# A four-layer graph network: pairs of 256 edges and a node tile, with a tensor product on aligned chunks

### What does this kernel compute?

```python
h = x0 @ W; out = segment_sum(h[src], dst)          # layers 0 to 2, each with its own scaling
...
h = silu(edge_scalars @ fc_w1 / sqrt(8)) * 1.679    # layer 3
w = h @ fc_w2 / sqrt(64)                            # w_a, w_b, w_c, w_d, 64 columns each
xg0, xg1 = y0[edge_src], y1[edge_src]               # 64 and 64 x 3
mid0 = w_a * xg0 * ea0
mid1 = w_b * einsum('euc,ec->eu', xg1, ea1) * INV_SQRT3
mid2 = (w_c * xg0)[:, :, None] * ea1[:, None, :]
mid3 = (w_d * ea0)[:, :, None] * xg1
agg = segment_sum(concat(mid0, mid1, mid2, mid3), edge_dst)      # 512 columns
```

### What was edited?

A pair is now (256 edges, tile): 391 duos of two aligned chunks give 440 pairs in place of 832. In the aggregations the two one-hot products of a pair gather in one bank, and VectorE adds the bank once. The tensor product uses the same pairs, the same gather indices, the same ring of 16 chunks and the one-hots that the third aggregation made and stored, so the separate windows with their tables, loads and stores go. In it the first 128 edges of a pair have their dot and outer products written out, by VectorE and ScalarE, as eight blocks that one product of 512 columns sums; the other 128 are done as before. GpSimd relays the landing of two chunks through one semaphore, and four engines read slots, landings, rows and tiles from tables eight at a time.

```diff
 T = N // P
 Q = 128
 WIN = 128
-WPI = 16
-WINDOWS = -(-((E + T * (WIN - 1)) // WIN) // WPI) * WPI
-STEPS = WINDOWS // WPI
+SPAN = 2 * WIN
 CHUNKS = -(-E // WIN)
-PAIRS = WINDOWS
+DUOS = CHUNKS // 2
+WPI = 8
+PAIRS = -(-(DUOS + T - 1) // WPI) * WPI
+STEPS = PAIRS // WPI
 LOADS_C = 8
 WC = -(-CHUNKS // LOADS_C)
 RING_C = 16
+RING_D = RING_C // 2
 PER_C = 4
 COUNT_BITS = 1023
 GROUPS_C = -(-CHUNKS // PER_C)
 GATES = GROUPS_C - RING_C // PER_C
+GATE_LOAD = 16
...
-GROUPS_W = 8
-WG = WINDOWS // GROUPS_W
+GROUPS_W = 4
+WG = PAIRS // GROUPS_W
...
@@ -714,20 +660,11 @@
                     pool.indirect_dma_start(
                         out=got_p[g][:, :], out_offset=None, in_=net.edges[:, :],
                         in_offset=bass.IndirectOffsetOnAxis(ap=net.first_edge_p[:, g:g + 1], axis=0)).then_inc(s_got_p, 16)
-                for g in range(GROUPS_W):
-                    pool.indirect_dma_start(
-                        out=got_w[g][:, :], out_offset=None, in_=net.edges[:, :],
-                        in_offset=bass.IndirectOffsetOnAxis(ap=net.first_edge[:, g:g + 1], axis=0)).then_inc(s_got_w, 16)
 
             @block.sync
             def _(sp):
                 sp.dma_start(got_c[:, :, :], net.edges[0:WC * LOADS_C * WIN, :].rearrange(
                     "(g l e) k -> l g (e k)", g=LOADS_C, l=WC)).then_inc(s_chunk, 16)
-                sp.wait_ge(s_all, 2)
-                sp.dma_start(net.src_w[:, :], all_src[:, :]).then_inc(s_kept, 16)
-                sp.wait_ge(s_all, 4)
-                sp.dma_start(net.dst_w[:, :], all_dst[:, :]).then_inc(s_kept, 16)
-                sp.wait_ge(s_kept, 32)
 
             @block.vector
             def _(dve):
...
-                def match(p):
-                    dve.tensor_scalar(hot[p % HOTS][:, :], net.iota_i[:, 0:HOT_W], net.dst_p[:, p:p + 1], None,
+                def match(n):
+                    if kept_hots is not None and n % BLOCK == 0 and n >= KEPT * BLOCK:
+                        dve.wait_ge(s_stored[n // BLOCK % KEPT], 16 * (n // BLOCK // KEPT))
+                    dve.tensor_scalar(hot(n), net.iota_i[:, 0:HOT_W], net.dst_p[:, n % 2, n // 2:n // 2 + 1], None,
                                       ALU.is_equal).then_inc(s_hot, 1)
-
-                def match_window(w):
-                    if w % BLOCK == 0 and w >= KEPT * BLOCK:
-                        dve.wait_ge(s_stored[w // BLOCK % KEPT], 16 * (w // BLOCK // KEPT))
-                    dve.tensor_scalar(window_hots[w // BLOCK % KEPT][:, w % BLOCK, :], net.iota_i[:, 0:HOT_W],
-                                      dst_w[:, w:w + 1], None, ALU.is_equal).then_inc(s_window, 1)
 
                 def add(i, w, tile):
...
-                        ahead = WPI * i + w + HOT_AHEAD
+                        ahead = WPI * i + w + PAIR_AHEAD
                         if ahead < PAIRS:
-                            match(ahead)
-                            if kept_hots is not None:
-                                match_window(ahead)
-                        if w == 13 and tile and root and to_x:
+                            match(2 * ahead)
...
+                        p = WPI * i + w
+                        pe.wait_ge(s_hot, 2 * p + 2)
+                        pe.wait_ge(s_add, p + 1)
                         pe.wait_ge(s_landed, landed[w] & COUNT_BITS)
-                        pe.matmul(net.bank[w % BANKS][0:P, 0:sums], hot[w % HOTS][:, 0:P], node_row(msg, slots[w]),
-                                  start=True, stop=True).then_inc(s_sum, 1)
-                        if w == 7 and tile and root:
+                        duo = msg[:, ds(slots[w], 1), :, :].rearrange("p a h d -> p (a h) d")
+                        for h in (0, 1):
+                            mm = pe.matmul(net.bank[w % BANKS][0:P, 0:sums], hot(2 * p + h)[:, 0:P], duo[:, h, :],
+                                           start=(h == 0), stop=(h == 1))
+                        mm.then_inc(s_sum, 1)
...
-                    sp.dma_start(dst_w, net.dst_w[:, :]).then_inc(s_dst, 16)
                 for c in range(CHUNKS):
                     sp.wait_ge(s_msg[c % RING_C], 16 * (c // RING_C) + 16)
-                    sp.sem_inc(s_landed, 1)
+                    if c % 2:
+                        sp.sem_inc(s_landed, 1)
                     g = (c + 10) // PER_C
                     if (c + 10) % PER_C == 0 and RING_C // PER_C <= g < GROUPS_C:
                         k = g - RING_C // PER_C
...
@@ -1911,127 +1834,183 @@
 
 BL = 8
 
-def tensor_product_edges(net, table, kept_hots, src_w):

+def tensor_product_edges(net, table, kept_hots):

     acc = net.acc_view(2 * D)
-    R, RW, RM, RB = 12, 6, 3, 4
+    RW, RE, RM, RB, LAG = 3, 3, 2, 4, 3
     with net.phase("tp") as ph:
-        src = [ph.sb(f"src{r}", [Q, D]) for r in range(R)]
-        weight = [ph.sb(f"weight{r}", [Q, ROW]) for r in range(RW)]
-        idx = [ph.sb(f"idx{r}", [Q, WPI], I32) for r in (0, 1)]
-        hot = [ph.sb(f"hot{r}", [Q, BLOCK, HOT_W]) for r in range(RB)]
+        src = ph.sb("src", [Q, RING_D, 2, 4, MUL])
+        weight = [ph.sb(f"weight{r}", [Q, 2, ROW]) for r in range(RW)]
+        hot = [ph.sb(f"hot{r}", [Q, 2, HOT_W]) for r in range(RB)]
         hots = [ph.sb(f"hots{r}", [Q, 3, P]) for r in range(RM)]
-        msg = [ph.sb(f"msg{r}", [Q, BL, MUL]) for r in range(RM)]
-        s_idx, s_src, s_idle = ph.sem("idx"), [ph.sem(f"src{r}") for r in range(R)], ph.sem("idle")
+        whole = [ph.sb(f"whole{r}", [Q, BL + 1, MUL]) for r in range(RE)]
+        parts = [ph.sb(f"parts{r}", [Q, BL, MUL]) for r in range(RM)]
+        s_src, s_idle = [ph.sem(f"src{r}") for r in range(RING_C)], ph.sem("idle")
         s_weight = [ph.sem(f"weight{r}") for r in range(RW)]
         s_hot = [ph.sem(f"hot{r}") for r in range(RB)]
-        s_hots, s_msg, s_sum, s_add = ph.sem("hots"), ph.sem("msg"), ph.sem("sum"), ph.sem("add")
+        s_landed, s_free = ph.sem("landed"), ph.sem("free")
+        s_dot, s_dot1, s_dot2, s_seven, s_spread = (ph.sem("dot"), ph.sem("dot1"), ph.sem("dot2"), ph.sem("seven"),
+                                                    ph.sem("spread"))
+        s_hots, s_whole, s_parts, s_sum, s_add = (ph.sem("hots"), ph.sem("whole"), ph.sem("parts"), ph.sem("sum"), ph.sem("add"))
         banks = net.bank
+
+        def batch(eng, values, p, row, most, least=0):
+
+            if p % WPI == 0:
+                loaded = load_values(eng, row[:, p:p + WPI], most, least=least)
+                values.update((p + k, value) for k, value in enumerate(loaded))
+            return values.pop(p)
+
+        def duo(slot, h):
+            return src[:, ds(slot, 1), h, :, :].rearrange("p a b n -> p (a b) n")
+
+        def scalar(p, h, c):
+            return weight[p % RW][:, h, 4 * MUL + c:4 * MUL + c + 1]
 
         with ph.block() as block:
             @block.sync
             def _(sp):
-                def load_hots(g):
-                    if g >= RB:
-                        sp.wait_ge(s_sum, BLOCK * (g - RB + 1))
-                    sp.dma_start(hot[g % RB][:, :, :].rearrange("p b n -> p (b n)"), kept_hots[g]).then_inc(s_hot[g % RB], 16)
-
-                load_hots(0)
-                for w in range(WINDOWS):
-                    if w % BLOCK == 0 and w + BLOCK < WINDOWS:
-                        load_hots(w // BLOCK + 1)
-                    if w % WPI == 0:
-                        first_edges = load_values(sp, net.win_tab[0:1, WINDOWS + w:WINDOWS + w + WPI], E)
-                    if w >= RW:
-                        sp.wait_ge(s_msg, w - RW + 1)
-                        sp.wait_ge(s_hots, w - RW + 1)
-                    sp.dma_start(weight[w % RW][:, :],
-                                 net.edge_rows[ds(first_edges[w % WPI], WIN), :]).then_inc(s_weight[w % RW], 16)
+                rows = {}
+                for p in range(PAIRS):
+                    if p >= RB:
+                        sp.wait_ge(s_sum, p - RB + 1)
+                    sp.dma_start(hot[p % RB][:, :, :].rearrange("p b n -> p (b n)"),
+                                 kept_hots[p // 2, :, p % 2 * 2 * HOT_W:(p % 2 + 1) * 2 * HOT_W]).then_inc(s_hot[p % RB], 16)
+                    first = batch(sp, rows, p, net.row_of_pair, (DUOS - 1) * SPAN)
+                    if p >= RW:
+                        sp.wait_ge(s_parts, p - RW + 1)
+                        sp.wait_ge(s_hots, p - RW + 1)
+                        sp.wait_ge(s_spread, p - RW + 1)
+                    sp.dma_start(weight[p % RW][:, :, :], net.edge_rows[ds(first, SPAN), :].rearrange(
+                        "(h q) k -> q h k", q=Q)).then_inc(s_weight[p % RW], 16)
 
             @block.gpsimd
             def _(pool):
-                for w in range(WINDOWS):
-                    if w % WPI == 0:
-                        pool.wait_ge(s_idx, w // WPI + 1)
-                        carry_wait(pool, s_idle)
-                    if w % BLOCK == 0 and w >= R:
-                        pool.wait_ge(s_msg, w - R + BLOCK)
+                def relay(d):
```

(182 more changed lines are left out.)

217 lines of the change are left out of this document (70 added, 147 removed).

### What does the profiler show before the change?

How to read it: one execution, slowest core, us unless ns; L and a number is a source line. 1 busy time by engine, 2 the same in 40 slices (tenths; PEclk the granted TensorE clock), 3 DMA queues, 4 the chain that set the end, 5 groups by cost and what they waited for, 6 DMA issues and landing times. The chain is left out here.

```text
span 5580.2 us, 103605 instructions
## 1 busy us (share of the span) xinstructions
PE 4528.8 (81%) x22630; PEld 3554.6 (64%) x22630; DVE 3627.5 (65%) x11469; ACT 1944.2 (35%) x5997; POOL 3600.2 (65%) x3935
## 2 busy tenths in 40 slices
PE   4677788878899987777777877777666799999998
PEld 3555555557798875555555655444333788888887
DVE  7556666666311129455555556666777799999995
ACT  1322222222322224222222252221000777777774
POOL 0167777774566651777777747777777377777771
PEclk9888988996999999888899888898787899999999
DMA  6255555552899984555555536766554488888885
GB/s 188 62 139 151 148 151 151 152 153 70 277 335 330 330 277 111 143 148 149 150 150 153 151 115 202 203 201 188 162 161 135 136 260 259 260 260 259 260 259 114
DMA packets 688912, 1046.85 MB, mean 188 GB/s; under 512 B 210427, under 2 KB 532825, under 8 KB 687664
## 3 DMA queue, kind: packets, MB, share of 16 engines
q0 software_dynamic: 174048, 461.21, 30.1%
q1 hardware_dynamic: 270449, 411.16, 23.7%
q10 hardware_dynamic: 243904, 168.82, 9.8%
HBM read 809.10 MB, written 237.32 MB: 188 GB/s over the span
## 5 line engine op out<-in xcount | busy, mean ns | idle before, releaser
L856 POOL DMA_INDIRECT agg_msg<-table,src_c x2346 | 2224.0, 948 | 714.3 <-issue 687.5
L964 PE MATMUL bank<-agg_msg,agg_hot 128*125 x4992 | 1674.2, 448 | 724.6 <-SPq L1059 491.2
L964 PEld LDWEIGHTS bank<-agg_msg,agg_hot 128*125 128x125 f32 x4992 | 1004.2, 217 | 1294.5 <-issue 1137.3
L882 DVE TENSOR_TENSOR acc<-acc,bank 125x256 f32 x2496 | 1047.0, 419 | 738.9 <-PE bank L964 716.4
L1967 POOL DMA_INDIRECT tp_src<-table,tp_idx x832 | 807.0, 970 | 296.4 <-issue 252.2
L1981 ACT ACTIVATE tp_hots<-tp_hot,tp_weight 128x125 f32<-128x125 f32 x2496 | 813.6, 390 | 277.3 <-PE bank L1998 237.5
L864 DVE TENSOR_SCALAR agg_hot<-iota_i,dst_p 128x126 f32<-128x126 f32 x2496 | 768.1, 309 | 53.0 <-PEq L1119 29.2
L1998 PEld LDWEIGHTS bank<-tp_msg,tp_hots 128*125 128x125 f32 x4992 | 680.3, 189 | 47.6
L1998 PE MATMUL bank<-tp_msg,tp_hots 128*125 128x128 f32 x4992 | 685.1, 274 | 0.0
L992 ACT ACTIVATE agg_made<-bank,agg_made 128x128 f32<-128x128 f32 x786 | 288.6, 367 | 859.5 <-PE bank L944 817.7
L1994 PE MATMUL bank<-tp_msg,tp_hot 128*125 128x256 f32 x1664 | 558.1, 417 | 29.5 <-DVE tp_msg L2019 28.1
(11 more groups left out here) (355 smaller groups left out, 5251.8 us busy)
## 6 DMA issues: line engine op xcount, KB each, us to landing
tp_weight<-edge_rows SPq DMA_DIRECT2D x832, 130.0 KB
edge_rows<-agg_made ACTq DMA_DIRECT2D x262, 390.0 KB, 3.6
acc<-in_L_w_laid_dram SPq DMA_DIRECT2D x162, 512.0 KB, 5.0
acc<-in_L_gnn_w_dram SPq DMA_DIRECT2D x162, 512.0 KB, 7.0
kept_hots<-acc ACTq DMA_DIRECT2D x208, 252.0 KB, 3.6
tp_hot<-kept_hots SPq DMA_DIRECT2D x208, 252.0 KB, 4.0
agg_msg<-table,src_c POOLq DMA_INDIRECT x2346, 2.9
table<-tab_out SPq DMA_DIRECT2D x40, 560.0 KB
```

Of the source, the lines that this page charges most:

```text
L856: pool.indirect_dma_start(out=msg[:, c % RING_C, 0:D], out_offset=None, in_=table[:, :], in_offset=bass.IndirectOffsetOnAxis(ap=net.src_c[ ...
L882: dve.tensor_tensor(row, row, bank[0:P, 0:D], ALU.add).then_inc(s_add, 1)
L964: pe.matmul(net.bank[w % BANKS][0:P, 0:sums], hot[w % HOTS][:, 0:P], node_row(msg, slots[w]), start=True, stop=True).then_inc(s_sum, 1)
```

### How fast was the old version?

| what | value |
|---|---|
| median of 3 runs | 5552.02 us (5547.19 to 5582.05) |
| the profiled execution | 5582.05 us, its span 5580.2 us |
| TensorE busy | 4528.8 us (81%) |
| VectorE busy | 3627.5 us (65%) |
| GpSimd busy | 3600.2 us (65%) |
| ScalarE busy | 1944.2 us (35%) |
| 1000 us of the tensor product, 4400 to 5400 us | TensorE 986.38, VectorE 982.26, ScalarE 760.27, GpSimd 748.51 us busy, DMA share 0.86, granted clock 0.99 |
| a stretch of the first aggregation, 560 to 1300 us | TensorE 586.23, VectorE 490.61, ScalarE 182.74, GpSimd 555.35 us busy, DMA share 0.54, granted clock 0.91 |

### What happened to the run time?

New time over old: 1.0288, so slower.

The changed kernel takes 5714.49 us (median of 4 runs, 5709.49 to 5737.39); the ratio to the kernel before is 1.0288, 95% interval 1.0249 to 1.0326. The kernel before took 5547.19, 5552.02, 5580.47 and 5582.05 us; over the 20 later runs of it its two medians were 5551.4 and 5552.6 us, so 5552.0 is used here.

The account below looks back on a forecast made before the run. The prediction took VectorE and GpSimd to bind the tensor product, with GpSimd's gathers the floor after the change. It summed 5552 - 37 (tensor product) - 30 (window stage) to about 5485 us, range 5440 to 5545.

Parts of the forecast that it names:

- The tensor product, "about 37 us saved": Last stage: 1057 us for 832 windows was to become an estimated 1020 us, about 37 us saved.
- VectorE's work, "2.13 us a pair, about 940 us": Tensor product: eight instructions and 1,536 columns per pair on VectorE, 2.13 us, about 940 us for 440 pairs.
- GpSimd's floor, "782 x 1.26 = 985 us": Tensor product: 782 gathers of 1.26 us each on GpSimd, 985 us, become the floor, with relays and register loads on top.
- The aggregations, "nothing": Three aggregations: half the additions go, but 782 gathers each stay at 0.94 + 0.30 us, so no gain.
- The window stage, "30 us": Window stage: twelve gathers dropped save 15 us; the flattening, turning and storing that follow save another 15 us, an estimate.
- The strongest way to the other side, "ScalarE's handovers stretch a pair to 2.6 us": Tensor product: ScalarE's added copies and handovers make it 1144 us, kernel 5610 us; slower by over 1% given 0.11.

### Why was the prediction wrong?

The prediction was 5485 us (5440 to 5545) and "faster"; measured were 5714.5 us, 2.9% slower. Of its three terms the largest, the tensor product, failed. The aggregations held, and the window stage, which turns the tables of indices ahead of it all, held in its amount but only half in its reason.

- **The tensor product, "about 37 us saved": wrong, it lost 196.5 us (1089.2 to 1285.7).** The step that failed took the stage's new time as the busier engine's work, 1020 us, as if the engines would always be fed, and put the wait for the edge weights at nothing. The edge weights are loaded into buffers used in turn, a ring. The change halves their number (six of 128 edges become three of 256, the same bytes) and makes each step of the ring nearly twice as long (1.27 us before, 2.27 now). The load of pair p (256 edges of one node tile) can be issued only when VectorE's products of pair p-3 have ended, and it takes a median of 3.2 us to land; VectorE has some 2.9 us of work in between (0.65 us of that pair's round, then a round of 2.27 us), and the half microsecond that is missing is paid again and again, with every landing that comes later than the median on top (up to 5.3 us). This is the main cause of the outcome, shown by a run: with a fourth weight buffer and a fifth one-hot buffer, nothing else changed, the kernel took 5558.4 us instead of 5714.5 and the tensor product 154 us less. With the buffer for the one-hot matrices alone it took 5686.4 us and the tensor product 1238.2, so that buffer gives 28 of the kernel's 156 us, or 47 of the stage's 154, and the rest, 128 or 107 us, comes with the fourth weight buffer.
- **VectorE's work, "2.13 us a pair, about 940 us": too low by 6%, before the register loads.** The prediction's own fit, 1.04 ns a column and 0.07 us an instruction, gives 2.16 us for eight instructions and 1,536 columns. Pairs that wait for nothing follow by 2.27 us, 999 us in all, so the written-out products did save VectorE work (832 windows of 1.27 us are 1057 us). But three tables (slots, landings and tiles), read into registers for eight pairs at a time, go with 59 us more of idle time on VectorE; the prediction had 35 us for relays and register loads together, on top of GpSimd's work and not of VectorE's. With four weight buffers and half of the gathers left out the tensor product took 1074.7 us: 999, 59, and 17 for its start, its end and what waits are left.
- **GpSimd's floor, "782 x 1.26 = 985 us": the count right, the price wrong.** With four weight buffers GpSimd started a gather every 1.43 us. The 0.31 us of issue stayed, but the gather's own time rose from a mean of 0.97 us before to 1.11, with 27% of the gathers above 1.1 us. Leaving half of them out, with the four weight buffers, gave 52 us (5558.4 to 5506.3). So even with the weights in time this change wouldn't have saved what was forecast: the kernel comes out at 1.0013 of the one before, with the whole gain of the window stage (33 us) spent in the tensor product (1131.7 against 1089.2 us).
- **The aggregations, "nothing": right.** 983, 984 and 986 us before, 987, 985 and 986 after, though VectorE's 2,496 additions there became 1,320. GpSimd's gathers, one every 1.25 us, set them in both kernels.
- **The window stage, "30 us": the amount right, half of it by luck.** The first gather of the aggregations starts at 261.5 us in place of 294.3, 33 us earlier. The twelve gathers that went are 15 us of it, as forecast. The other 15 us were to come from the flattening, turning and storing behind the gathers, but all that followed from the first of these gathers on became only 17 us shorter with the twelve. The remaining 16 us came ahead of the stage, where the prediction had nothing: the first of these gathers starts at 170.0 us in place of 186.0.
- **The strongest way to the other side, "ScalarE's handovers stretch a pair to 2.6 us": the direction came, by another mechanism.** Pairs took 2.89 us, but without ScalarE's term of the dot product the kernel still took 5683.9 us, 31 us less; with the fourth weight buffer in place the same removal was worth 3 us in the tensor product.

So of the tensor product's 1286 us, by the runs in the order in which they took the limits away: 154 are the rings (1285.7 - 1131.7), 57 the gathers (1131.7 - 1074.7), 59 the register loads, 999 VectorE's own pace, and 17 start, end and the rest.

What stays open: how the gain that came with the fourth weight buffer (128 us by the medians) divides between that buffer by itself and its joint effect with the fifth one-hot buffer, and how the lateness of the landings divides between the load's length and the traffic of the other queues.

### What carries over to other kernels?

Making the unit of work twice as large at the same memory halves the buffers of a ring. Before the sum of busy times is believed, write down for each ring when the last reader of a buffer ends, add the load's time from issue to landing, and see how much work lies in between: here 0.2 and 3.2 us of issue and load against some 2.9 us of work. The six small buffers before left 6.9 us between a buffer's last reader and the next product from it, and VectorE waited for the weights once, for 5.5 us at the start; four large ones leave 5.2 us. And room for a buffer that is missing may be found in a table that is dead in the stage.

### What did the runs show of the hardware that was not expected?

**A gather's length depends on when it starts against VectorE's products.** In the kernel with four weight buffers, gathers that start within 0.2 us after the start of VectorE's product of 384 columns (two operands in SBUF) took a mean of 1.41 us (50 of them), 0.2 to 0.4 us after it 1.15 us (40), and 0.4 to 0.6 us after it 0.96 us (42). Those that start 0.8 to 1.0 us after it, while VectorE adds a PSUM bank, took 0.945 us (154). The longest are those that start from 0.05 us ahead of the product of 128 columns, which the one of 384 follows at once, to 0.2 us after that start: a mean of 1.62 us, a median of 1.71 (129). That is as if a gather that starts during such products were held until the last of them ends. GpSimd's timeline in that kernel, with two of the long ones among short ones:

```profile
5000.45 0.95 POOL L1910 DMA_INDIRECT tp_src<-table,src_c  x1 [0.30 <-issue]
5001.70 1.71 POOL L1910 DMA_INDIRECT tp_src<-table,src_c  x1 [0.30 <-issue]
5003.72 0.96 POOL L1910 DMA_INDIRECT tp_src<-table,src_c  x1 [0.30 <-issue]
5004.98 0.95 POOL L1910 DMA_INDIRECT tp_src<-table,src_c  x1 [0.30 <-issue]
5006.23 1.71 POOL L1910 DMA_INDIRECT tp_src<-table,src_c  x1 [0.30 <-issue]
```

The gather at 5001.70 starts just ahead of VectorE's products of 128 and 384 columns (5001.71 and 5001.91, 0.55 us), and it is 0.76 us longer than its neighbour; the end of the products at 5002.46 is 0.76 us after its start. In the kernel before, both engines had a period of 1.27 us, and 709 of 832 gathers started 0.4 to 0.6 us after the start of the 384-column product, where they took 0.96 us. The lock-step hid the price, and the change broke it. The cause is read from start times alone; no run moved them by themselves. The Trainium skill, page SBUF — State Buffer, section SBUF: two separate sides, says that GpSimd and VectorE share a pair of ports to SBUF as an exclusive lock, which an operation of VectorE with two SBUF inputs takes against one of GpSimd that reads SBUF, and that the descriptors of a DMA issued from GpSimd can't be written while VectorE holds the pair in a 2-port mode. The lengths here agree with a wait until the end of the product, 0.76 us of it in the long gather above. They show it in one direction only: VectorE's product of 384 columns took 0.54 to 0.56 us all through the stage, though gathers that had started before it were under way.

**A load of registers from a table isn't free even where it is issued ahead.** It took 0.60 to 0.86 us on VectorE's queue, and three of them in eight pairs went with 1.07 us of VectorE's idle time.
